# Layer 2 and attention's output product on plain fp32 operands, with double-buffered h and reordered lists

## What was changed

`w2` and `h` are one fp32 tile each in place of a high and a low one, and `layer2` does one plain fp32 matmul a product in place of three fp32r passes. `h_high`, `h_low`, the split of W2 and the split of be2 go; the relu writes h into one of two buffers, by the parity of the block. `out_product` reads y and `wo` as plain fp32, so `y_high`, `y_low` and the split of `wo` go. The routing weights are no longer split (17 steps of `route` become 13) and have three buffers. The bias and the ones of its matmul have 128 rows, of which all but three of the bias are zero, in place of 3. The projections of attention and layer 1 stay on halves. The lists of all engines are reordered, more dependencies are stated as waits, and `warm_second` moves to the end of TensorE's list. W1's own split stays.

```diff
-        w2 = sbr("w2", [P, KT, E * D])
+        w2 = sb("w2", [P, KT, E * D])
...
-        ones3 = sb("ones3", [3, P], BF16)
+        ones = sb("ones", [P, P], BF16)
...
-        bias3 = sb("bias3", [3, 2, E, D], BF16)
+        bias = sb("bias", [P, 2, E, D], BF16)
...
-        hT = sbr("hT", [P, E, KT * PT])
...
+        hT = [sb(f"hT{i}", [P, E, KT * PT]) for i in range(2)]
...
         def layer2(pe, r, n):
 
             eh, j = step2(r, n)
-            if j == 0:
-                pe.wait_ge(low_done[r][eh], 2)
+            pe.wait_ge(S["relu"], r * 8 + 4 * (eh + 1))
...
-            pe.matmul(bank[:], ones3[:], bias3[:, 1, 2 * eh:2 * eh + 2, :].rearrange("r e f -> r (e f)"),
+            pe.matmul(bank[:], ones[:], bias[:, 1, 2 * eh:2 * eh + 2, :].rearrange("r e f -> r (e f)"),
                       start=True, stop=False, skip_group_check=True)
             for e in (2 * eh, 2 * eh + 1):
                 for h in range(KT):
                     tok = slice(h * PT + j * P, h * PT + (j + 1) * P)
-                    m = exact_product(pe, bank[:, (e % 2) * D:(e % 2 + 1) * D], part(hT, slice(None), e, tok),
-                                      part(w2, slice(None), h, slice(e * D, (e + 1) * D)), False,
-                                      e % 2 == 1 and h == KT - 1)
+                    m = pe.matmul(bank[:, (e % 2) * D:(e % 2 + 1) * D], hT[r % 2][:, e, tok], w2[:, h, e * D:(e + 1) * D],
+                                  start=False, stop=e % 2 == 1 and h == KT - 1, skip_group_check=True)
             m.then_inc(S["l2"], 1)
...
-            c.link(dve.scalar_tensor_tensor(wnew[:], sexp[:], 0.5, srec[:].unsqueeze(2).to_broadcast([P, 2, E]),
+            after(dve, S["alpha"], 2 * (r - 2))
+            after(dve, S["wtr"], r - 2)
+            c.done(dve.scalar_tensor_tensor(wgt[r % 3][:], sexp[:], 0.5, srec[:].unsqueeze(2).to_broadcast([P, 2, E]),
                                             ALU.mult, ALU.mult))
-            after(dve, S["wtr"], r)
-            c.link(dve.tensor_copy(whi[:], wnew[:]))
-            c.done(dve.tensor_copy(wsplit[:, :, 0:2 * E].rearrange("p j (r e) -> p j r e", r=2),
-                                   whi[:].bitcast(F32).unsqueeze(2).to_broadcast([P, 2, 2, E])))
-            c.done(dve.tensor_tensor(wsplit[:, :, 2 * E:3 * E], wnew[:], whi[:].bitcast(F32), ALU.subtract))
...
-        def h_high(dve, r, e):
-
-            dve.wait_ge(S["relu"], r * 8 + 2 * e + 2)
-            dve.tensor_copy(hT[0][:, e, :], hT32[:, e, :]).then_inc(S["hhi"], 1)
-
-        def h_low(eng, r, e):
-            eng.wait_ge(S["hhi"], r * 4 + e + 1)
-            eng.tensor_tensor(hT[1][:, e, :], hT32[:, e, :], hT[0][:, e, :].bitcast(F32), ALU.subtract)\
-               .then_inc(low_done[r][e // 2], 1)
...
             act.wait_ge(S["tr"], r * 4 + e + 1)
-            if r > 0:
-                act.wait_ge(low_done[r - 1][e // 2], 2)
+            after(act, S["l2"], 4 * (r - 2) + 2 * (e // 2) + 2)
             for h in range(KT):
                 n = e * KT + h
-                act.activation(hT32[:, e, h * PT:(h + 1) * PT], TB[e % 2][:, h * PT:(h + 1) * PT], ACT.Relu,
+                act.activation(hT[r % 2][:, e, h * PT:(h + 1) * PT], TB[e % 2][:, h * PT:(h + 1) * PT], ACT.Relu,
                                scale=cols[:, n:n + 1], bias=cols[:, 8 + n:9 + n]).then_inc(S["relu"], 1)
...
         def out_product(pe, b):
-            pe.wait_ge(y_done[b - FIRST_OWN], 1)
+            pe.wait_ge(gated_done[b - FIRST_OWN], 1)
+            pe.wait_ge(aw_loaded["o"], 16)
...
-                    m = exact_product(pe, scan_bank("o", b)[:, j * D:(j + 1) * D],
-                                      part(yT, slice(None), k, slice(j * P, (j + 1) * P)),
-                                      part(wp["o"], slice(None), k),
-                                      j == 0 and k == 0, j == 1 and k == KT - 1)
+                    m = pe.matmul(scan_bank("o", b)[:, j * D:(j + 1) * D], kvc[b % 2][:, k * PT + j * P:k * PT + (j + 1) * P],
+                                  wo_s[:, k], start=j == 0 and k == 0, stop=j == 1 and k == KT - 1,
+                                  skip_group_check=True)
...
+        def center_second(act, eh):
+
+            act.wait_ge(prep[1][eh], KT + 1)
+            for at, mean in weight_rows(1, eh):
+                act.activation(w2[at], w2[at], ACT.Identity, bias=mean).then_inc(w_ready[1][eh], 1)
```

The second FFN's part of TensorE's list, as an example of the reordering:

```diff
             x_transpose(pe, 5)
-            warm_second(pe, 0)
             gate_scores(pe, 5)
             h_transpose(pe, 4, 0)
             h_transpose(pe, 4, 1)
             layer1(pe, 5, 0)
             layer1(pe, 5, 1)
             h_transpose(pe, 4, 2)
+            layer2(pe, 4, 0)
             h_transpose(pe, 4, 3)
-            layer2(pe, 4, 0)
-            weights_transpose(pe, 5)
             layer1(pe, 5, 2)
             layer1(pe, 5, 3)
```

More of the change, by code:

```diff
@@ L95, in macaron_kernel @@
         g2b = sb("g2b", [P, E * D])
-        be2r = sb("be2r", [3 * E, D], F32R)
+        be2s = sb("be2s", [E, D])
         names = ["ar", "ai", "k", "v", "g", "q", "o"]
-        wp = {n: sbr(f"w_{n}", [P, KT, D]) for n in names}
+        wp = {n: sbr(f"w_{n}", [P, KT, D]) for n in names[:-1]}
+        wo_s = sb("wo_s", [P, KT, D])
         rows = sb("rows", [18, P])
-        take_low = sb("take_low", [3 * E, 1])
         cols = sb("cols", [P, 18])
@@ L113, in macaron_kernel @@
         wmeans = sb("wmeans", [P, 2, 2, KT * 2])
-        shared = [sb(f"shared{i}", [P, 2 * E * D]) for i in range(5)]
+        shared = [sb(f"shared{i}", [P, 2 * E * D]) for i in range(4)]
         st_x = sb("st_x", [P, 2, 6])
@@ L130, in macaron_kernel @@
         sexp = sb("sexp", [P, 2, E])
-        wnew = sb("wnew", [P, 2, E])
-        whi = sb("whi", [P, 2, E], F32R)
         sden = sb("sden", [P, 2])
         srec = sb("srec", [P, 2])
-        wgt = [sb(f"wgt{i}", [P, 2, E]) for i in range(2)]
-        wsplit = sb("wsplit", [P, 2, 3 * E])
-        wT = sb("wT", [3 * E, PT], F32R)
+        wgt = [sb(f"wgt{i}", [P, 2, E]) for i in range(3)]
+        wT = sb("wT", [E, PT])
         junk = sb("junk", [P, 8, D], BF16)
@@ L147, in macaron_kernel @@
         u = [shared[2 + i][:].rearrange("p (j f) -> p j f", j=2) for i in range(2)]
-        hT32 = shared[4][:].rearrange("p (e t) -> p e t", e=E)
-        hT = sbr("hT", [P, E, KT * PT])
-        be2_raw = shared[4][0:3 * E, 0:D]
-        w_raw = [shared[i][:].rearrange("p (k f) -> p k f", k=KT) for i in range(2)]
+        hT = [sb(f"hT{i}", [P, E, KT * PT]) for i in range(2)]
+        w_raw = shared[0][:].rearrange("p (k f) -> p k f", k=KT)
         st_t = sb("st_t", [P, 2, 6])
@@ L174, in macaron_kernel @@
         wp_raw = dict(zip(names, (b[1].rearrange("p (k f) -> p k f", k=KT)
-                                  for b in (sqa, sqb, mag, phi, flip, kvb, kvc))))
+                                  for b in (sqa, sqb, mag, phi, flip, kvb))))
         x_loaded = [sem(f"x_loaded{i}") for i in range(BLOCKS)]
@@ L180, in macaron_kernel @@
                              for what in ("loaded", "ready"))
-        w_high = [sem(f"w{layer + 1}_high") for layer in range(2)]
+        w_high = sem("w1_high")
         prep = [[sem(f"w{layer + 1}_means{eh}") for eh in range(2)] for layer in range(2)]
@@ L184, in macaron_kernel @@
         g2_loaded, bias_loaded, keep_loaded = sem("g2_loaded"), sem("bias_loaded"), sem("keep_loaded")
-        be2_loaded, be2_ready = sem("be2_loaded"), sem("be2_ready")
-        aw_loaded, aw_ready, aw_high = sem("aw_loaded"), sem("aw_ready"), sem("aw_high")
+        be2_loaded = sem("be2_loaded")
+        aw_loaded = {n: sem(f"w_{n}_loaded") for n in names}
+        aw_ready, aw_high = sem("aw_ready"), sem("aw_high")
         consts, cols_tr, cols_ok = sem("consts"), sem("cols_tr"), sem("cols_ok")
@@ L193, in macaron_kernel @@
             "ln", "lnact", "xf", "base", "xtr", "xhi", "xlo", "gate", "route", "rexp",
-            "wtr", "wev", "rmm", "radd", "l1", "sq", "rstd", "norm01", "norm23", "tr", "relu", "hhi", "l2", "zsq", "zstd", "zfree", "alpha")}
+            "wtr", "wev", "rmm", "radd", "l1", "sq", "rstd", "norm01", "norm23", "tr", "relu", "l2", "zsq", "zstd", "zfree", "alpha")}
         A = {n: sem(f"at_{n}") for n in (
@@ L560, in x_high @@
             act.wait_ge(S["xtr"], r + 1)
+            after(act, S["l1"], 4 * (r - 1))
+            after(act, S["gate"], r - 1)
             act.activation(xT[r % 2][0], px(r)[:], ACT.Copy).then_inc(S["xhi"], 1)
@@ L581, in norm01 @@
             run = 2 * r + j
-            if r < 2 and j == 0:
+            if r == 0 and j == 0:
                 for eh in range(2):
-                    act.wait_ge(w_ready[r][eh], 2 * KT)
+                    act.wait_ge(w_ready[0][eh], 2 * KT)
             act.wait_ge(S["sq"], run * E + E)
@@ L656, in project @@
         def project(pe, n, b):
+            pe.wait_ge(aw_ready, len(names) - 1)
+            pe.wait_ge(A["zlo"], b + 1)
             for h in range(KT):
@@ L852, in z_high @@
```

(294 more changed lines are left out.)

287 lines of the change are left out of this document (72 added, 215 removed).

## The program it belongs to

```python
def expert(w1, bb1, gg1, bbe1, w2, bb2, gg2, bbe2):
    h = jax.nn.relu(_layernorm(xf @ w1 + bb1, gg1, bbe1))
    return _layernorm(h @ w2 + bb2, gg2, bbe2)
...
# attention: q, k, v, a, g = projections of the normalized x
_, y = jax.lax.associative_scan(binary_operator, (a_complex, kv_), axis=1)
y = q * jnp.real(y)
y = y * jax.nn.silu(g)
return y @ wo
...
x = x + 0.5 * ffn(layernorm(x)); x = x + attn(layernorm(x)); x = x + 0.5 * ffn(layernorm(x))
```

## Where the time went without the edit

| what | value |
|---|---|
| time, median of 3 runs | 229.76 us (229.66 to 230.06) |
| the profiled execution: span of its slowest core | 229.3 us |
| spans of the 8 cores | 223.3 to 229.3 us |
| TensorE (PE), busy share of the span | 183.0 us, 80% |
| VectorE (DVE) | 191.9 us, 84% |
| ScalarE (ACT) | 152.0 us, 66% |
| GpSimd (POOL) | 91.5 us, 40% |
| share of the chain that ended last | DVE 34%, PE 20%, issue 4%, ACT 3% |

### Its profile

The page is one execution under the profiler, slowest core; times in us unless marked ns, Lnnn a source line. Parts: engine busy times, 40 slices in busy tenths (PEclk is TensorE's granted clock), DMA queues, the critical chain, the costliest instruction groups (busy, mean ns, idle before and its releaser), DMA issues.

```text
span 229.3 us, 3541 instructions; the slowest of 8 cores (223.3 to 229.3 us)
## 1 busy us (share of the span) xinstructions
PE 183.0 (80%) x1113; PEld 145.3 (63%) x1113; DVE 191.9 (84%) x424; ACT 152.0 (66%) x459; POOL 91.5 (40%) x104
## 2 busy tenths in 40 slices
PE   5269679899899899898999564691296999999790
PEld 3256357577767577786888454691285867668580
DVE  3288749798998999999999988999999776856985
ACT  3362568876986798697967759467560246788742
POOL 6600000136587518169849640452405310000991
PEclk9958775999999999999999999798578899999978
DMA  5589400000000000000000000000000000000002
GB/s 149 132 222 324 144 1 3 0 0 0 3 0 3 3 0 0 1 3 0 1 3 0 1 3 0 0 0 0 0 3 0 0 1 0 4 0 0 3 23 69
DMA packets 6650, 6.30 MB, mean 27 GB/s; under 512 B 1066, under 2 KB 6504, under 8 KB 6632
## 3 DMA queue, kind: packets, MB, share of 16 engines
q1 hardware_dynamic: 6520, 6.06, 9.2%
q10 hardware_dynamic: 16, 0.01, 0.0%
q0 software_dynamic: 96, 0.01, 0.0%
HBM read 5.54 MB, written 0.52 MB: 26 GB/s over the span
## 4 chain that ended last, share of the span: by engine, by line
DVE 34%; PE 20%; issue 4%; ACT 3%; DVEq 1%; ACTq 0%
PE bank L246 6%; DVE x L541 5%; PE bank L247 4%; PE bank L248 4%; DVE kvb L803 4%; DVE phi L781 3%; DVE kvc L803 3%; DVE shared L508 2%; PE bank L373 2%; DVE sqa L776 2%; DVE phi L788 2%; DVE hT_hi L487 2%; DVE hT_lo L491 1%; DVE sqa L786 1%; ACT junk L573 1%
## 5 line engine op out<-in xcount | busy, mean ns | idle before, releaser
L573 ACT ACTIVATE junk<-bank 128x256 bf16<-128x256 f32 x96 | 35.9, 383 | 21.1 <-PE bank L338 13.0
L246 PE MATMUL bank<-w_hi,hT_hi 128*128 128x256 f32 x96 | 30.0, 313 | 0.0
L247 PE MATMUL bank<-w_lo,hT_hi 128*128 128x256 f32 x96 | 27.3, 285 | 0.0
L248 PE MATMUL bank<-w_hi,hT_lo 128*128 128x256 f32 x96 | 27.3, 285 | 0.0
L246 PE MATMUL bank<-w_hi,xT_hi 128*128 128x512 f32 x48 | 22.8, 475 | 3.5 <-ACT shared L590 3.5
L266 PE MATMUL bank<-zeros 128*128 128x256 bf16 x160 | 22.9, 307 | 2.4 <-POOL zeros L1120 2.4
L602 ACT ACTIVATE shared<-bank,cols 128x256 f32<-128x256 f32 x48 | 23.8, 566 | 1.2 <-PE bank L373 1.1
L246 PEld LDWEIGHTS bank<-w_hi,hT_hi 128*128 128x128 f32 x96 | 18.5, 193 | 6.1 <-issue 6.1
L626 POOL TENSOR_TENSOR shared<-shared,alpha 128x256 f32<-128x256 f32 x7 | 5.6, 801 | 40.0 <-DVE alpha L531 36.2
L266 PEld LDWEIGHTS bank<-zeros 128*128 128x128 bf16 x160 | 17.0, 110 | 6.1 <-POOL zeros L1120 2.4
L247 PE MATMUL bank<-w_lo,xT_hi 128*128 128x512 f32 x48 | 20.0, 417 | 0.0
(11 more groups left out here) (223 smaller groups left out, 571.0 us busy)
## 6 DMA issues: line engine op xcount, KB each, us to landing
shared<-in_L_ffn_W SPq DMA_DIRECT2D x8, 256.0 KB, 4.9
x<-in_x SPq DMA_DIRECT2D x4, 256.0 KB, 7.0
g2b<-in_L_ffn_g SPq DMA_DIRECT2D x1, 512.0 KB, 7.0
out_x<-x SPq DMA_DIRECT2D x4, 128.0 KB, 1.7
sqa<-in_L_attn_wa SPq DMA_DIRECT2D x1, 256.0 KB, 6.2
sqb<-in_L_attn_wa SPq DMA_DIRECT2D x1, 256.0 KB, 6.5
mag<-in_L_attn_wk SPq DMA_DIRECT2D x1, 256.0 KB, 6.7
phi<-in_L_attn_wv SPq DMA_DIRECT2D x1, 256.0 KB, 6.5
```

What stands on the lines that cost most here:

```text
L246: pe.matmul(out, lh, rh, start=first, stop=False, skip_group_check=True)
L247: pe.matmul(out, lh, rl, start=False, stop=False, skip_group_check=True)
L248: return pe.matmul(out, ll, rh, start=False, stop=last, skip_group_check=True)
L573: act.activation(junk[:, to + e, :], bank[:, e * D:(e + 1) * D], ACT.Square, accum_out=sums[:, e:e + 1]).then_inc(signal, 1)
```

## Measured

New time over old: 0.967, so faster.

The changed kernel takes 222.56 us (221.59 to 223.88, 4 runs), the kernel before 229.91 us in the same comparison. The ratio is 0.967, 95% interval 0.962 to 0.972: faster by 3.3%.

What follows compares the result with a forecast made beforehand. TensorE and VectorE both nearly full in blocks 0 to 3, so TensorE limits the gain: 11 us off VectorE's path less 5 on TensorE, setup 1, tail 2.5 less 2, is 7.5 us: 222.5 us, range 216 to 231.

Steps and rivals of the forecast that it cites:

- relief of VectorE: Up to 175 us: about 11 of VectorE's 14 us of casts, subtractions and routing-weight splits could come off the path.
- price of a plain product on TensorE: Layer 2: a plain product takes 0.45 us against 0.38, 0.3 us more a step, 7 us over 24 steps.
- lower bound of 0.13 us for a transpose: Eight plain fp32 transposes of 128 columns take 1.04 us, 0.13 each, so 256 columns cost at least 0.26 us.
- 1 in setup: In setup: a gain of 1 us.
- 2.5 in the tail: In the tail: the shorter way from relu to layer 2 gives 2.5 us; dearer products take 2.
- case for a slower kernel: Plain product above 0.55 us: 11 us more in blocks 0 to 3, 5.5 in the tail, about 232 us; slower 0.14.

## Looking back

### Why the time was forecast rightly and its parts were not

**The forecast.** It named 222.5 us, in a range of 216 to 231, and 222.56 was measured. But that was luck: the sum behind it had a relief of VectorE that was far too large and no term for the padding of the bias, and the two cancelled. The terms that it did have add up to a gain of 7.5 us. The changed kernel with the bias and the ones put back on 3 rows has all of them and gained 1 us at most (228.72, ratio 0.998, 0.995 to 1.001); the padding, left out of the sum, gave the other 6.2.

**The main cause.** The kernel is faster because of two reliefs on two engines that were both full, 56.98 and 56.86 of 60 us between 60 and 120 us before. The larger one is the padding of the bias from 3 to 128 rows: alone on the old kernel it took 229.9 to 224.86 us, and the changed kernel without it took 228.72, the time of before within the measurement's uncertainty. The smaller one is the work that plain operands take from VectorE, less their own price on TensorE. On top of the padding, with every list in the order of the kernel before (the old order), plain operands took 224.86 to 222.58 us. That 2.3 is a difference: with the casts and subtractions of h kept as dead work the same kernel took 228.76, so the plain products cost 3.9 us there (224.86 to 228.76) and dropping that work gave 6.2 back. The second buffer of h, the unsplit routing weights and the unsplit y came with the plain operands in all these runs and were not tried alone.

**Missed: the padding.** The prediction gave it no term. It makes each of the 24 layer-1 steps (six passes and the bias matmul) 0.31 us shorter (1.92 to 1.61) and each of the 24 layer-2 steps (the bias matmul and its products) 0.2 (1.83 to 1.63 in halves, 2.15 to 1.94 with plain products), some 12 us of TensorE. The shape alone seemed free: the matmul has the same 512 columns either way. The rows of weight loads (PEld) and matmuls (PE) show where the time was. Weight loads of the changed kernel with 3 rows:

```profile
207.69 0.09 PEld L368 LDWEIGHTS bank<-bias,ones 3*128 3x128 bf16 x1 [0.17 <-issue]
208.00 1.59 PEld L373 LDWEIGHTS bank<-w,hT 128*128 128x128 f32 x8 [0.23 <-issue]
```

The load for the bias starts at 207.69, the time of its matmul's own record, and the load for the products only at 208.00, 0.31 us later, when the products start too. With 128 rows:

```profile
198.78 0.10 PEld L368 LDWEIGHTS bank<-bias,ones 128*128 128x128 bf16 x1
198.99 1.70 PEld L373 LDWEIGHTS bank<-w,hT 128*128 128x128 f32 x8
```

Here the load for the bias starts at 198.78, 0.21 us ahead of its matmul (198.99), under the products of the step before, and the load for the next products at 198.99, under the bias matmul, 0.22 us ahead of them. In a layer-1 step with 128 rows the load for the bias has the time of its own matmul (195.21), but the load for the next pass starts at 195.21 too:

```profile
195.21 0.10 PEld L317 LDWEIGHTS bank<-bias,ones 128*128 128x128 bf16 x1 [0.28 <-issue]
195.21 0.20 PEld L225 LDWEIGHTS bank<-w_hi,xT_hi 128*128 128x128 f32 x1
```

Few rows are not slow by themselves. Where two bias matmuls of 3 rows follow each other in the kernel before, they start 0.23 us apart, and the load of the second starts 0.22 us ahead of it; only the product of 128 rows behind them comes 0.30 later. And 12 rows right behind 3 start after 0.04 us:

```profile
204.77 0.38 PE L338 MATMUL bank<-bias,ones 3*128 3x512 bf16 x1
205.00 0.37 PE L390 MATMUL bank<-bias,ones 3*128 3x512 bf16 x1
205.30 0.38 PE L246 MATMUL bank<-w_hi,hT_hi 128*128 128x256 f32 x1
...
204.78 0.09 PEld L390 LDWEIGHTS bank<-bias,ones 3*128 3x128 bf16 x1
...
190.12 0.38 PE L338 MATMUL bank<-bias,ones 3*128 3x512 bf16 x1
190.16 0.58 PE L356 MATMUL bank<-be2r,wT 12*128 12x256 f32 x2
```

In the changed kernel it is the other way round, 4 rows behind a bias of 128 rows, and they start 0.32 us later:

```profile
178.75 0.39 PE L317 MATMUL bank<-bias,ones 128*128 128x512 bf16 x1
179.07 0.48 PE L335 MATMUL bank<-be2s,wT 4*128 4x256 f32 x1
```

So what costs time in these traces is the step between 128 rows and a few, in either direction. Loads were hidden between neighbours of 128 rows and between neighbours of 3 and 12 rows, so the count need not be equal. That the rows of the bias make the difference is borne out by the runs that change them alone; why the array does it, and where between 12 and 128 it begins, was not tried. The Trainium skill, page "TensorE: Matmul & The Clock Gate", section "The mechanism", says in one line that loads overlap matmuls in flight only when their row group differs. These rows, where loads on all 128 rows run under matmuls on all 128 rows and a load on 128 doesn't run under a matmul on 3, show otherwise, and the measurement decides. The same section says of a load into the background weight buffer, too, that it is pulled ahead of matmuls in flight; that fits the loads on 128 rows, though no row here shows which buffer a load took.

**Right: the price of a plain product on TensorE.** It was taken as 0.45 us, with 0.3 us more a step and 7 us in all. Four products take 1.72 us, 0.43 each, and the step 0.31 more (1.63 to 1.94). The Trainium skill, page "FP8 and Floating Point Precision", section "TensorE Precision Notes", says that true fp32 takes four passes through the array. By that rule an estimate from a row of the changed kernel is 0.44 us: the 512 bf16 columns of a bias matmul take 0.22 us to the next start (198.99 to 199.21), so 256 columns take 0.11 and four passes 0.44; the trace agrees with 0.43. One reading behind the 0.45 was off without harm: the lower bound of 0.13 us for a transpose came from busy time, and from start to start eight transposes take 0.88 us (200.93 to 201.81), 0.11 each. What the dearer products cost the kernel was less than the 7 us charged for them, 3.9 by the comparison above.

**Wrong: what the relief of VectorE is worth.** I let 11 of VectorE's 14 us come off the path ahead of the tail, 1 in setup and 2.5 in the tail, 14.5 in all, against 7 for TensorE's dearer products. With TensorE relieved by the padding, dropping the casts and subtractions of h was worth 6.2 us (228.76 to 222.58). With TensorE full, the whole relief was worth less than the products cost: with plain products, 3 rows and the old order VectorE fell to 38.37 of 60 us, and yet the kernel took 234.29 us, with TensorE busy 59.86 of 60. The prediction itself says that time is won only as far as TensorE lets it, and its sum didn't hold to that. My case for a slower kernel asked for a product above 0.55 us to reach 232 us. In the old order the kernel went past that, to 234, with a product of 0.43; what failed was not the price but the gains set against it.

**Where it was won.** The median over the cores of three moments in one profiled execution of each kernel, in us: the start of the normalization that makes z, attention's input, of block 3 (the first feed-forward layer is then over), attention's output of block 3 added to x, and the end of the core's span. "Old order" is the lists of the kernel before, "new order" those of the changed kernel.

| kernel | z of block 3 | output added | end |
|---|---|---|---|
| before | 126.4 | 184.4 | 227.3 |
| before, 128 rows | 124.6 | 181.5 | 222.1 |
| plain, 3 rows, old order | 127.7 | 185.7 | 229.4 |
| plain, 128 rows, old order | 122.4 | 178.5 | 220.2 |
| plain, 128 rows, old order, casts of h as dead work | 124.9 | 181.9 | 224.8 |
| plain, 3 rows, new order | 122.9 | 181.1 | 225.6 |
| changed kernel | 118.7 | 176.7 | 219.4 |

The changed kernel has all its gain at z of block 3, 7.7 us, and then nothing: 58 us for the scans and 43 for the second feed-forward layer, as before. The forecast had 7 us ahead of the scans or in them and nearly nothing in the tail, and both came out so, but not for its reasons. The padding alone gained 2.3 us in the tail (42.9 to 40.6) and 1.1 in the scans (58.0 to 56.9), and the changed kernel doesn't have these gains.

**Not forecast: what the new order does.** With 3 rows it is worth 5.6 us (234.29 to 228.72). With 128 rows it is worth nothing that the times show (222.58 and 222.56): z of block 3 comes 3.7 us earlier, and the scans and the tail give it back, 58.0 against 56.1 us and 42.7 against 41.7. The tail of the changed kernel holds a stretch at TensorE's lower clock: on each of its eight cores one of the 5 us from 180 to 185 and 185 to 190 us has a granted clock of 0.51 to 0.62, while with the old order and 128 rows it is 1.00 there on all of them. Busy time and granted clock of TensorE in the changed kernel, then in the one with the old order:

```profile
180.00:185.00 5.00, 3.14 (x17) 0.81 0.00 0
185.00:190.00 5.00, 5.00 (x16) 0.51 0.00 2
```

```profile
180.00:185.00 5.00, 5.00 (x28) 1.00 0.00 0
185.00:190.00 5.00, 4.46 (x30) 1.00 0.00 2
```

In the changed kernel the granted clock falls to 0.51, the 1.2 GHz level, after a stretch with TensorE busy 3.14 of 5 us. At that level the passes of a layer-1 step up to its bias take 2.71 us, in place of 1.48 later in the same kernel (193.73 to 195.21), and the next step takes 2.32 in place of 1.61:

```profile
185.74 0.78 PE L225 MATMUL bank<-w_hi,xT_hi 128*128 128x512 f32 x1
...
188.45 0.65 PE L317 MATMUL bank<-bias,ones 128*128 128x512 bf16 x1
...
190.77 0.39 PE L317 MATMUL bank<-bias,ones 128*128 128x512 bf16 x1
...
193.73 0.48 PE L225 MATMUL bank<-w_hi,xT_hi 128*128 128x512 f32 x1
```

The two steps take 1.9 us more of TensorE at a time when it is full. That this is what the tail lost is an estimate from these rows; no run removed it. What the scans lose by the new order was not taken apart either.

### What to carry to other kernels

Where two engines are full together, price the change on both: relief of one shows only as far as the other has room, so VectorE's relief was worth 6.2 us with TensorE relieved, while the whole of the plain operands without the padding made the kernel 4.5 us slower. Small helper matmuls between large ones deserve a look at the loads beside them: read from start to start, not by busy time, and try a bias matmul padded with zeros to the 128 rows of its neighbours. And a forecast that meets the number isn't yet right in its parts: only runs with one part undone told that the padding carried most of it.

### What the runs showed of the hardware

- A 512-column bf16 matmul with weights of 3 rows between fp32 or fp32r matmuls of 128 rows takes 0.31 us from its start to the next start and holds up its neighbours; with 128 rows, 125 of them zeros in the bias, a layer-1 step around it is 0.31 us shorter and a layer-2 step 0.2. In these kernels the added rows cost nothing and saved time.
- The step in rows costs, not the small count: 3 rows behind 3 start 0.23 us apart with the load hidden, 12 rows start 0.04 us behind 3, and 4 rows behind 128 start 0.32 us later.
- A plain fp32 product of 256 columns takes 0.43 us, against about 0.38 for three fp32r passes (1.51 us for twelve, with the gap behind the bias), and 0.35 at their steady pace of 0.118 us a pass.
- At a granted clock of 0.51 the passes of a layer-1 step up to its bias took 2.71 us, at 1.00 they took 1.48.
